# Sample 5's branch behind the last step, rests ahead of the third selection, no warming transposes

### What is the reference?

```python
# y: (B, T, 4 * 256), x1: the residual
x_norm = y * rsqrt(mean(y * y, axis=-1) + eps)
H_res = sinkhorn(x_norm @ W_res.T + base, iterations=50)     # (B, T, 4, 4)
H_pre, H_post = softmax(x_norm @ W_pre.T + ...), softmax(x_norm @ W_post.T + ...)
H_res = (1 - g) * I + g * H_res
x_pre = einsum("btnc,btn->btc", streams(y), H_pre)           # the gather
branch = x_pre @ W_branch                                     # the branch
out = x1 + einsum("btij,btjc->btic", H_res, streams(y)) + einsum("btc,btn->btnc", branch, H_post)
```

### What was edited?

The branch of sample 5 joins those of samples 6 and 7 behind the last step. The gathered streams of samples 6 and 7 are written into the tiles of the second layer's input (`x1n`), which the transposes have read by then, and no longer into `xp`. Two iterations of chain 0 move from step 6 into step 2; steps 6 and 7 have one iteration less each in all, and two iterations of chains 1 and 3 more come behind the steps. On TensorE, three rests (tiles 8, 9 and 10) stand ahead of the third selection and their three mixings behind it, the last of the rests in a third pair of banks and with its `post` in the tile `sq`; the fourth selection stands between the rest and the mixing of tile 11; `keep_warm` is gone.

```diff
     AHEAD = 2
+    LATE = NB - 3
+    THIRD = NT - 2
...
         STARTS = {2: 0, 4: 1, 6: 2}
-        SHARES = {2: (1, 3, 3, 3), 3: (3, 3, 3, 3), 4: (2, 3, 3, 3), 5: (3, 3, 3, 3), 7: (4, 3, 3, 0)}
-        FIRST_REST, SECOND_SHARES = (1, 3), (0, 0, 3, 3)
+        SHARES = {2: (1, 4, 4, 3), 3: (3, 3, 3, 3), 4: (2, 3, 3, 3), 5: (3, 3, 3, 3), 7: (3, 3, 3, 0)}
+        FIRST_REST, SECOND_SHARES = (1, 1), (0, 2, 3, 2)
         BEFORE_LAST_LOW = 2
-        WARM_ITERS, WARM_LAST = 3, 40
...
         def unit(k):
...
+        def unit_bank(n):
+
+            return T_BANK if n == THIRD else 2 * (n % 2)
+
+        def post_home(n):
+
+            return sq[:, 0:H2].rearrange("p (t q) -> p t q", q=NS) if n == THIRD else post[n % 2]
+
+        def xp_home(b, t):
+
+            return xp[t][:, :] if b <= LATE else x1n[b - LATE - 1][:, t * C:(t + 1) * C]
+
         def xp_bank(b):
...
-            return T_BANK + 1 if b == NB - 2 else LG_BANK
+            return T_BANK + 1 if LATE <= b < NB - 1 else LG_BANK
...
         def chain_res(c):
...
             def last_gather(b):
...
                 pool.wait_ge(hd_step, HD_OPS * (b + 1) + 1)
-                pool.wait_ge(xpT_done, b)
+                pool.wait_ge(xt_done, 4 * NB)
                 prod = sq[:, :].rearrange("p (r c) -> p r c", r=NS)
...
                     pool.wait_ge(xp_step, 8 * b + 3 * t + 2)
-                    nc.gpsimd.tensor_tensor(xp[t][:, :], sq[:, 0:C], sq[:, C:H2], ALU.add).then_inc(xp_step, 1 + 2 * t)
+                    nc.gpsimd.tensor_tensor(xp_home(b, t), sq[:, 0:C], sq[:, C:H2], ALU.add).then_inc(xp_step, 1 + 2 * t)
                     pool.wait_ge(xp_step, 8 * b + 3 + 5 * t)
...
             def mix_block(k):
...
                     evac_xT(1, 0)
-                else:
+                elif b <= LATE:
                     evac_xp(b - 1)
...
                 if not first:
-                    evac_branch(b - 1)
+                    if b <= LATE:
+                        evac_branch(b - 1)
                     evac_xT(b + 1, 0)
...
                 evac_y_half(b, 1, 1)
-                evac_xp(b - 1)
+                evac_xp(b - 2)
...
             def post_block(n, tile):
...
-                wait(act, pm_done, n - 1)
+                if n == THIRD:
+                    act.wait_ge(xp_step, 8 * NB)
+                else:
+                    wait(act, pm_done, n - 1)
                 for q in range(NS):
-                    ins = nc.scalar.activation(post[n % 2][:, :, q], ident[:, :], ACT.Copy, scale=hp[:, tile, 1, q:q + 1])
+                    ins = nc.scalar.activation(post_home(n)[:, :, q], ident[:, :], ACT.Copy, scale=hp[:, tile, 1, q:q + 1])
                 ins.then_inc(post_done, 1)
...
             def mix_block(k):
...
             mix_block(0)
-            evac_branch(NB - 2)
+            evac_branch(NB - 3)
+            evac_xp(NB - 2)
...
             def evac_mix(n, to):
...
                 act.wait_ge(pm_done, n + 1)
-                b = 2 * (n % 2)
+                b = unit_bank(n)
                 nc.scalar.activation(to[:, :, :].rearrange("p (b j) c -> p b (j c)", b=2), PS[:, b:b + 2, :],
...
             evac_mix(1, mr[1])
+            evac_branch(NB - 2)
             post_block(3, MIXED + 1)
...
                 elif not (isinstance(b, int) and b == 1):
-                    pe.wait_ge(br_ev, b - 1)
+                    pe.wait_ge(br_ev, min(b - 1, LATE))
                 for i, (a, xx) in enumerate(((av_hi, xT_hi), (av_lo, xT_hi), (av_hi, xT_lo))):
...
             def heads(b):
-                wait(pe, xpl_done, min(b, NB - 2))
+                wait(pe, xpl_done, min(b, LATE))
                 for t in range(NTOK):
...
             def branch_transposes(b):
-                if b == NB - 2:
+                if LATE <= b < NB - 1:
                     pe.wait_ge(xl_done, 4 * NB)
+                    pe.wait_ge(xpl_done, b)
                 for t in range(NTOK):
...
                     for c in range(2):
-                        tr = pe.transpose(PS[:, xp_bank(b), (2 * t + c) * P:(2 * t + c + 1) * P], xp[t][:, c * P:(c + 1) * P],
+                        tr = pe.transpose(PS[:, xp_bank(b), (2 * t + c) * P:(2 * t + c + 1) * P], xp_home(b, t)[:, c * P:(c + 1) * P],
                                           ident[:, :])
...
             def branch(b):
...
                 pe.wait_ge(xpl_done, b + 1)
+                if b > LATE:
+                    pe.wait_ge(br_ev, b)
                 for t in range(NTOK):
...
                 base(b, 0, 1)
-                if not last:
+                if b <= LATE:
                     branch_transposes(b - 1)
...
                 base(b, 1, 0)
-                if not last:
+                if b <= LATE:
                     branch(b - 1)
...
             def region(n, j):
-                b = 2 * (n % 2)
+                b = unit_bank(n)
                 return PS[:, b + j // 2, (j % 2) * C:(j % 2 + 1) * C]
...
             def rest_part(n, tile, xs, done):
...
                     pe.wait_ge(y_ev, 4 * NB)
+                elif n == THIRD:
+                    pe.wait_ge(hs_step, 4)
                 else:
...
                 for h in range(2):
-                    pe.matmul(PS[:, 2 * (n % 2) + h, :], ident[:, :], xs[:, 2 * h:2 * h + 2, :].rearrange("p j c -> p (j c)"),
+                    pe.matmul(PS[:, unit_bank(n) + h, :], ident[:, :], xs[:, 2 * h:2 * h + 2, :].rearrange("p j c -> p (j c)"),
                               start=True, stop=False)
...
                 pe.wait_ge(br_ev, tile // NTOK + 1)
-                pt = post[n % 2][:, :, :].rearrange("p t q -> p (t q)")
+                pt = post_home(n)[:, :, :].rearrange("p t q -> p (t q)")
                 for j in range(NS):
...
-            def keep_warm(c):
-
-                pe.wait_ge(hs_step, 2 * c)
-                pe.wait_ge(k_step[c], 3 + K_OPS * (SINKHORN - 1 - WARM_ITERS))
-                for i in range(WARM_LAST):
-                    pe.transpose(PS[:, SEL_BANK + i // 4 % 2, (i % 4) * P:(i % 4 + 1) * P], ident[:, :], ident[:, :])
-
             def mix_rest(k):
...
-            branch_transposes(NB - 2)
+            branch_transposes(NB - 3)
             select(0)
...
                 mix_rest(k)
-            branch(NB - 2)
+            branch(NB - 3)
+            branch_transposes(NB - 2)
             for k in range(2):
                 mix_part(unit(k), k)
+            branch(NB - 2)
             rest_only(2, 0)
...
             rest_only(11, 3)
-            keep_warm(2)
+            for k in range(GROUP, MIXED - 1):
+                mix_rest(k)
             select(2)
-            for k in range(GROUP, GROUP + 2):
-                mix_rest(k)
-            for k in range(GROUP, GROUP + 2):
+            for k in range(GROUP, MIXED - 1):
                 mix_part(unit(k), k)
-            for k in range(GROUP + 2, MIXED):
-                mix(k)
-            keep_warm(3)
+            mix_rest(MIXED - 1)
             select(3)
+            mix_part(unit(MIXED - 1), MIXED - 1)
             for i in range(LAST):
...
             def gather(b):
...
-                wait(dve, xpT_done, b)
+                if b <= LATE:
+                    wait(dve, xpT_done, b)
+                else:
+                    dve.wait_ge(xt_done, 4 * NB - 2)
                 for t in range(NTOK):
-                    nc.vector.tensor_scalar(xp[t][:, :], y[t][:, 0:C], hp[:, NTOK * b + t, 0, 0:1], None, ALU.mult).then_inc(xp_step, 1)
+                    nc.vector.tensor_scalar(xp_home(b, t), y[t][:, 0:C], hp[:, NTOK * b + t, 0, 0:1], None, ALU.mult).then_inc(xp_step, 1)
                 for r in range(1, NS):
...
                         dve.wait_ge(xp_step, 8 * b + 2 * r + t - 1)
-                        nc.vector.scalar_tensor_tensor(out=xp[t][:, :], in0=y[t][:, r * C:(r + 1) * C],
-                                                       scalar=hp[:, NTOK * b + t, 0, r:r + 1], in1=xp[t][:, :],
+                        nc.vector.scalar_tensor_tensor(out=xp_home(b, t), in0=y[t][:, r * C:(r + 1) * C],
+                                                       scalar=hp[:, NTOK * b + t, 0, r:r + 1], in1=xp_home(b, t),
                                                        op0=ALU.mult, op1=ALU.add).then_inc(xp_step, 1)
...
             def lo_xp(b):
...
                 share(0)
-                if not first and not last:
+                if 0 < b <= LATE:
                     lo_xp(b - 1)
...
             pick(0)
+            lo_xp(NB - 3)
+            iterations(3, 1, 3)
             lo_xp(NB - 2)
```

### What does the profiler show before the change?

One profiled execution on the slowest core, in us unless ns is written; L12 is line 12 of the kernel. 1 busy time (PEld: TensorE's weight loads), 2 busy tenths in 40 slices (PEclk: granted clock), 3 DMA queues, 4 the chain that ended last, 5 costly groups with the idle time before them and its releaser, 6 DMA issues.

```text
span 735.0 us, 10499 instructions
## 1 busy us (share of the span) xinstructions
PE 704.0 (96%) x3331; PEld 480.8 (65%) x3356; DVE 548.9 (75%) x1882; ACT 386.9 (53%) x672; POOL 95.8 (13%) x68
## 2 busy tenths in 40 slices
PE   8999999999999999999998999999999997899796
PEld 5445464656527566445656888888888885667675
DVE  4559787979841977693774436888999999999944
ACT  2256856666643565845654653353544553787232
POOL 0110600302030032462040000000000003100010
PEclk9999999999999999999999999999999999999999
DMA  7997346558734334854043303214033065757724
GB/s 292 407 411 313 100 172 213 190 174 297 285 131 159 141 131 143 298 187 174 29 144 102 125 6 130 95 35 130 4 128 127 4 234 169 231 169 230 221 94 144
DMA packets 52479, 124.37 MB, mean 169 GB/s; under 512 B 6211, under 2 KB 31939, under 8 KB 46920
## 3 DMA queue, kind: packets, MB, share of 16 engines
q1 hardware_dynamic: 51128, 120.96, 46.4%
q10 hardware_dynamic: 1296, 2.74, 1.0%
HBM read 97.96 MB, written 25.72 MB: 168 GB/s over the span
## 4 chain that ended last, share of the span: by engine, by line
PE 69%; DVE 20%; ACT 6%; DMA 2%; issue 2%; SPq 1%; ACTq 0%; DVEq 0%
PE PS L1300 20%; PE PS L1106 14%; PE PS L1183 10%; PE PS L1094 7%; DVE kprod L1857 4%; DVE ksum L1863 3%; PE PS L1288 3%; DMA x_raw<-x_tr_dram 2%; PE PS L1115 2%; DVE kb L1868 2%; DVE ka L1868 2%; PE PS L1217 2%; PE PS L1274 2%; PE PS L1469 1%; PE PS L1336 1%
## 5 line engine op out<-in xcount | busy, mean ns | idle before, releaser
L1106 PE MATMUL PS<-w_raw,x_raw 128*128 128x512 f32 x288 | 127.5, 595 | 0.8 <-ACT hbuf L684 0.4
L1300 PE MATMUL PS<-w_hi,xT_hi 128*128 128x512 f32 x256 | 101.9, 398 | 0.0
L1300 PE MATMUL PS<-w_hi,xT_lo 128*128 128x512 f32 x256 | 100.0, 391 | 0.0
L1300 PE MATMUL PS<-w_lo,xT_hi 128*128 128x512 f32 x256 | 99.8, 390 | 0.0
L1106 PEld LDWEIGHTS PS<-w_raw,x_raw 128*128 128x128 f32 x288 | 53.5, 190 | 62.5 <-issue 62.2
L599 POOL TENSOR_TENSOR xres<-xres,vecs 128x1024 f32<-128x1024 f32 x16 | 43.2, 2718 | 213.6 <-DMA xres<-x_tok_dram 213.6
L1863 DVE TENSOR_REDUCE ksum<-kprod 128x16 f32<-128x64 f32 x392 | 69.3, 211 | 2.0
L723 ACT ACTIVATE qT<-PS,round_c 128x1024 bf16<-128x1024 f16 x32 | 35.4, 1107 | 48.1 <-PE PS L1115 48.0
L1183 PE MATMUL PS<-w3q,qT 128*128 128x512 bf16 x245 | 56.6, 379 | 1.1 <-ACT qT L723 0.5
L1183 PE MATMUL PS<-w1q,qT 128*128 128x512 bf16 x242 | 56.0, 379 | 0.9 <-issue 0.2
L1300 PEld LDWEIGHTS PS<-w_hi,xT_lo 128*128 128x128 f32 x256 | 48.1, 188 | 10.4
(11 more groups left out here) (228 smaller groups left out, 1374.0 us busy)
## 6 DMA issues: line engine op xcount, KB each, us to landing
w_raw<-cond_w_dram SPq DMA_DIRECT2D x31, 1024.0 KB, 5.5
x_raw<-x_tr_dram SPq DMA_DIRECT2D x32, 256.0 KB, 6.3
stage<-w_dram SPq DMA_DIRECT2D x16, 512.0 KB, 16.7
xres<-x_tok_dram SPq DMA_DIRECT2D x8, 1024.0 KB, 8.5
x_scratch<-x1buf SPq DMA_DIRECT2D x16, 512.0 KB, 6.4
x1n<-x_scratch SPq DMA_DIRECT2D x16, 512.0 KB, 6.5
y_scratch<-y SPq DMA_DIRECT2D x16, 512.0 KB, 3.5
my<-y_scratch SPq DMA_DIRECT2D x12, 512.0 KB, 4.3
```

The costliest lines, as they stand in the source:

```text
L1106: mm = pe.matmul(PS[:, 2 * t + h, :], x_raw[pr][:, c, t * P:(t + 1) * P], w_raw[pr][:, c, h * H2:(h + 1) * H2], start=(pr == 0 and c == 0) ...
L1300: pe.matmul(PS[:, 2 * t + h, :], xx[:, c, t * P:(t + 1) * P], ws[c // 2][:, c % 2, h * H2:(h + 1) * H2], start=(c == 0 and xx is xT_hi and ...
```

### How fast was the old version?

| what | value |
|---|---|
| time, median of 3 runs (lowest to highest) | 738.62 us (736.62 to 738.80) |
| the profiled execution: its time, its span | 736.9 us, 735.0 us |
| granted TensorE clock over the span | 0.994 of full speed |
| busy: TensorE matmuls, VectorE, ScalarE, GpSimd | 704.0, 548.9, 386.9, 95.8 us |
| chain that ended last: TensorE, VectorE, ScalarE | 69%, 20%, 6% of the span |
| TensorE waiting for others from 600 us on | 15.0 us (4.0, 3.2, 2.0, 1.8, 1.6, 1.3, 0.9, 0.2) |
| stream of `y` for a unit, from issue to landing | 4.3 us, median of 12 |

### What did the forecast say?

VectorE's Sinkhorn chains and TensorE's units were taken to set the end in turn. Gross 0.7 + 10.3 + 4.5 + 1.7 = 17.2 us, less about 4.3 given back and 1.5 half clock: net 11.4, so 727.2 us, range 722.5 to 732.0.

### Did it help?

The kernel now needs 1.7% less time.

| | kernel before | changed kernel |
|---|---|---|
| median (lowest to highest) | 738.71 us (736.62 to 738.80), 4 runs | 725.26 us (724.47 to 727.47), 4 runs |
| ratio, with its 95% interval | 1 | 0.9829 [0.9801, 0.9857] |
| the same kernels in a second comparison | 737.40 us, 9 runs | 726.12 us, 5 runs; ratio 0.9844 [0.9822, 0.9867] |
| profiled execution: time, span | 736.9 us, 735.0 us | 727.47 us, 725.7 us |
| granted TensorE clock over the span | 0.994 | 0.991 |

The change takes off 11 to 13 us, 1.6 to 1.7%; the intervals of the two comparisons overlap, so the two agree. The forecast was 727.2 us. The profiled execution of the changed kernel is the longest of its four; the other three had spans of 722.7 to 723.8 us at a clock of 0.996 and 0.997.

What follows compares the result with a forecast made beforehand.

Steps and rivals of the forecast that it cites:

- Three rests, 10.3 us: Before the third selection TensorE idled 3.98 us and warmed 6.22 us; three rests of 3.44 us move there, gaining 10.3 us.
- the second warming: TensorE's warming before the fourth selection, 4.5 us, was to go.
- the 1.75 us wait for the masks: TensorE's wait after the warming before the fourth selection; the last mixing was to hide it, counted as 1.7 us.
- The branch's move brings 0.7 us: Behind the last step, VectorE's chains: sample 5's branch leaves step 6, work returns behind the steps; net 0.7 us earlier.
- the steps 1.9 us shorter: Without sample 5's branch matmuls in step 6 and one iteration in each last step, the steps end 1.9 us earlier.
- the wait for the last activation 2.5 us shorter: Behind the last step TensorE stood 3.17 us for the last activation; this was to lose some 2.5 us.
- 3.85 us of VectorE's work back: Two iterations of two chains (3.25 us) and one low part (0.6 us) come back behind the step, ahead of later chains.
- The third rest starts near 691.8: Ahead of the third selection: tile 10's stream, issued at 687.1, lands some 5 us later, holding the third rest.
- the first block comes near 698.3: Selection ends near 696.2; TensorE waits for picking and first block until about 698.3, part of about 4.3 us given back.
- The 0.7 us wait before the last rest: TensorE's wait ahead of the last rest, counted as a cost within the about 4.3 us given back.
- About 1.5 us of half clock: Short TensorE gaps without warming were to cost a further 1.5 us of half clock.
- The strongest rival: After the third selection's gap TensorE stays at 1.2 GHz, some 18 us of matmuls double, about 745 us; slower: chance 0.04.

### Why was the prediction right?

The changed kernel took 725.26 us against 738.71 before, and 726.12 against 737.40 in a second comparison; 727.2 us had been forecast, in a range of 722.5 to 732.0 us. **The main cause is TensorE's order behind the steps: with it alone the kernel took 726.1 us against 738.2, a ratio of 0.9842, as the whole change did in its second comparison (0.9844); the branch's move alone measured 0.9999.** Distances in us from the end of the steps' matmuls, each from the profile of its kernel ("last branch" is the product of sample 7's branch):

| kernel | steps end at | first rest | last branch | third selection | last mixings | end |
|---|---|---|---|---|---|---|
| before | 610.36 | 4.6 | 29.7 | 83.3 | 113.0 | 124.6 |
| changed | 609.87 | 2.3 | 31.2 | 87.0 | 104.1 | 115.8 |
| changed, second time | 609.15 | 2.6 | 31.4 | 87.9 | 103.5 | 115.2 |
| order alone | 610.21 | 4.6 | 29.7 | 86.0 | 102.1 | 113.8 |
| branch's move alone | 610.09 | 2.3 | 31.1 | 85.3 | 114.9 | 126.6 |

Rows of the kernel before on which its distances rest, and one more for a wait that is judged below:

```profile
610.36 0.60 PE L1326 MATMUL PS<-ident,xp 128*128 128x128 f32 x4
...
640.08 0.36 PE L1336 MATMUL PS<-wb_hi,xpT_hi 128*128 128x256 f32 x1 [1.86 <-DVE xpT_lo L1790]
...
693.62 1.08 PE L1353 MATMUL PS<-hres,sel 128*128 128x64 f32 x8
...
705.80 1.96 PE L1425 MATMUL PS<-mr,ident 128*128 128x512 f32 x4 [0.71 <-ACT mr L1027]
```

Point by point:

- *Three rests, 10.3 us, fill the gap ahead of the third selection, the second warming and the 1.75 us wait for the masks go.* Right. The selection starts 3 to 5 us later, and the last mixings 9 to 11 us sooner; no other term is of that size.
- *The branch's move brings 0.7 us: the steps 1.9 us shorter, the wait for the last activation 2.5 us shorter, and 3.85 us of VectorE's work back.* The first two parts were right. From the first low-rank product of step 1 to the end of the steps TensorE needed 200.7 us before (409.68 to 610.36) and 198.7 after (411.18 to 609.87); the wait fell from 3.17 to 0.86 us; the branch of sample 7 then came 1.4 us later behind the steps. The parts as given add up to 0.55 us and not to 0.7, and no run shows a gain: alone the move measured 737.97 us against 738.19, an interval from 0.8 us less to 0.7 us more, and on top of the order 0.9829 and 0.9844 against 0.9842. In the old order the third chain, which holds the selection, ended 83.2 us behind the steps before and 84.7 with the branch's move alone, so 1.5 of the 2.0 us were taken back (the chain's last operation, before and with the branch's move alone):

```profile
693.28 0.23 DVE L1892 TENSOR_SCALAR hres<-hres,gate_c 128x16 f32<-128x16 f32 x1
694.51 0.23 DVE L1922 TENSOR_SCALAR hres<-hres,gate_c 128x16 f32<-128x16 f32 x1
```

  In the new order the load of tile 10 holds, which this term left out: the third rest started 81.0 us behind the steps with the order alone, and 83.4 and 84.3 us in the two profiles of the changed kernel. That takes back all that the shorter steps gave.
- *The third rest starts near 691.8, held by the load of tile 10; the first block comes near 698.3.* Right in kind, and in size once a shift is taken off. The profiled execution shows 693.31 and 700.06, with steps that end at 609.87 where the forecast of 1.9 us less gives 608.5. That shift of some 1.5 us comes from 226 to 232 us, where TensorE's granted clock was 0.72 against 1.00 in the kernel before. In the second profile of the changed kernel (693.48 and 700.23, steps that end at 609.15) the two came 1.0 and 1.2 us later behind the steps than forecast. With the third rest put behind the selection, the selection started at 694.80, when its chain was done, instead of 697.03, which shows the hold; the time was 726.56 us against 726.12 beside it, so no gain. The 0.7 us wait before the last rest was counted as given back, but it stood in the kernel before too (0.71 us at 705.80 above, 0.72 in the changed kernel): that term should have been nothing.
- *About 1.5 us of half clock for short gaps without warming.* That is what it costs where it falls, and from the third rest on it fell in two of the five profiles of kernels with the new order. The three mixings took 6.92 us in one execution of the changed kernel and 5.45 us in another, with the same wait of 2.20 us ahead of them; with the order alone the third rest's four matmuls took 3.43 us instead of 1.98. The second profile of the changed kernel, that with the fourth warming put back and that with two rests ahead had next to nothing of it there. The Trainium skill, page "TensorE: Matmul & The Clock Gate", section "Part 1: The HAM clock gate (the "warmup" mystery)", says that the number of slow matmuls at a kernel's start varies from run to run; the 6.92 and 5.45 us show such a variation in the middle of one.
- *The strongest rival: half clock to the end, 745 us.* It did not come. After the gap of 12.07 us in the old order without warmings, TensorE was back at full clock within the selection and one rest, 2.0 us lost. The 156 ns of each transposition in the first warming, from which the rival was drawn, are a mean over 40: in the kernel before the granted clock was 0.50 from 689 to 691 us and 1.00 from 692 to 693.6, so it was back before they ended.

Why the warmings could go deserves a number of its own. In the old order, leaving both out gave 0.8 to 1.1 us, since 3.7 of the 4.4 us saved came back as half clock (1.94 us instead of 1.08 for the third selection, 3.12 instead of 1.94 for the identity part of the rest behind it, 8.86 instead of 7.17 for the last mixings, which there followed a wait of 1.75 us). In the new order, putting the fourth selection's back added 4.9 to 6.7 us, of which the profile shows 4.4 as the transposes themselves, and bought nothing: the last mixings took 7.17 us with it and without it, and TensorE comes to them straight from a rest, a selection and a mixing. So rests in the gap do most of the warming's work and their own.

What stays open: the first comparison measured 13.4 us (10.6 to 14.7 by its interval) and the second 11.3. The profile's terms add up to 10.8 with the first profile of the changed kernel (2.0 in the steps, 8.8 behind them) and to 11.3 with the second (1.8 and 9.5). Part of the first difference is which executions were profiled: that of the kernel before was 1.8 us shorter than its median, that of the changed kernel 2.2 us longer. Another part may be the clock, whose mean over the span was 0.996 or 0.997 in three of the first four runs of the changed kernel and 0.985 to 0.994 in 21 runs of the kernel before; how much was not isolated. Nor was the gain of the order split by runs any further than the fourth warming: what the rests in the gap and the hidden wait of 1.75 us bring each is read from the profiles.

### What carries over to other kernels?

Where an engine waits for a chain of another engine, look for work of its own stream that does not need the chain's result, and count how far back the buffers of that work allow it to be pulled: here three rests, bounded by the load of the third. A filler that only keeps the clock up is worth its price only while nothing real can stand in its place, so price it again after every change of the order around it. Work taken out of a busy stage and put behind it gives nothing if what it waits for there moves back by the same amount.

### What did the runs show of the hardware?

Stretches of half clock also came far ahead of the part that the change reorders: at 226 to 232 us in the first profile of the changed kernel and in that with the fourth warming put back (0.72 in both), and at 400 to 408 us with the branch's move alone and with two rests ahead (0.65 and 0.67 from 404 to 408). In the other four profiles, that of the kernel before among them, the clock was 1.00 at both places. The changed kernel's stretch table (us, then busy times, with the granted clock before the DMA share):

```profile
222.00:226.00 4.00, 4.00 (x22) 3.35 (x22) 0.00 (x0) 2.81 (x3) 0.00 (x0) 1.00 0.06 20
226.00:232.00 6.00, 6.00 (x51) 5.20 (x51) 0.36 (x1) 1.70 (x4) 0.00 (x0) 0.72 0.61 218
```

TensorE was recorded busy through both stretches, and the second profile of the same kernel has neither stretch of half clock, so a single profile can be 1.5 us late with nothing changed in the kernel. Whether the branch's move makes it more likely is open: all four profiles with it are of kernels that have the move, and one profile of such a kernel and all three without the move are free of it. Distances from a common event inside the trace are safer than absolute times.

While GpSimd wrote the blocks (4.06 us from 698.96), VectorE's products of one chain grew from 0.23 us to 1.07 for the first and 0.43 for the next three, and its reciprocals stayed at 0.25:

```profile
698.74 0.24 DVE L1888 RECIPROCAL ka<-ksum 128x16 f32<-128x16 f32 x1
699.02 1.07 DVE L1877 TENSOR_TENSOR kprod<-kmat_t,ka 128x64 f32<-128x64 f32 x1
700.12 0.22 DVE L1883 TENSOR_REDUCE ksum<-kprod 128x16 f32<-128x64 f32 x1
700.37 0.25 DVE L1888 RECIPROCAL kb<-ksum 128x16 f32<-128x16 f32 x1
700.66 0.43 DVE L1877 TENSOR_TENSOR kprod<-kmat,kb 128x64 f32<-128x64 f32 x1
...
703.67 0.23 DVE L1877 TENSOR_TENSOR kprod<-kmat_t,ka 128x64 f32<-128x64 f32 x1
```

The Trainium skill, page "GPSIMD Engine Reference", section "1. Specifications", has the two engines share their SBUF interfaces and contend for them where a VectorE instruction has two inputs in SBUF; by that rule the products slow down and the reciprocals do not, and the trace agrees.
